# Activation tiles of an attention pass: loaded as f32 and cast on VectorE instead of cast by the DMA queue

**Profiler page.** How to read it: one execution, slowest core, us unless ns; L and a number is a source line. 1 busy time by engine, 2 the same in 40 slices (tenths; PEclk the granted TensorE clock), 3 DMA queues, 4 the chain that set the end, 5 groups by cost and what they waited for, 6 DMA issues and landing times.

```text
span 1004.3 us, 12256 instructions; the slowest of 8 cores (997.6 to 1004.3 us)
## 1 busy us (share of the span) xinstructions
PE 929.7 (93%) x4263; PEld 416.0 (41%) x4349; DVE 430.9 (43%) x705; ACT 286.4 (29%) x438; POOL 13.1 (1%) x28
## 2 busy tenths in 40 slices
PE   3699899999999989999998999999899999989998
PEld 0244344444444434443443444444344444434443
DVE  1343224123322275167328517732751773384064
ACT  2476221421114501620450152044015204401300
POOL 1000000000000000000000000000000000000000
PEclk9799999999999999999999999999999999999999
DMA  9379999209240002100300310130021011002002
GB/s 174 64 124 146 174 198 159 42 10 159 43 168 1 1 1 97 71 1 38 130 1 1 122 47 1 43 126 1 1 110 59 1 43 42 1 1 84 2 0 85
DMA packets 10523, 64.47 MB, mean 64 GB/s; under 512 B 2144, under 2 KB 2400, under 8 KB 6880
## 3 DMA queue, kind: packets, MB, share of 16 engines
q0 software_dynamic: 3456, 28.38, 17.1%
q1 hardware_dynamic: 7008, 35.30, 9.4%
HBM read 75.28 MB, written 16.78 MB: 92 GB/s over the span
## 4 chain that ended last, share of the span: by engine, by line
PE 75%; DVE 12%; DMA 5%; issue 5%; ACT 3%; DVEq 0%; ACTq 0%; POOLq 0%
PE pb L399 21%; PE pb L313 15%; PE pb L428 13%; PE pb L442 11%; PE pb L249 6%; PE pb L267 4%; DMA WQb<-WQ 4%; DVE cumS L622 3%; DVE yn L594 3%; PE pb L408 3%; DVE cumS L633 3%; DMA x<-xT 1%; PE pb L438 1%; ACT L806 1%; PE pb L413 1%
## 5 line engine op out<-in xcount | busy, mean ns | idle before, releaser
L428 PE MATMUL pb<-yn,R1Tb 128*128 128x512 bf16 x500 | 121.0, 381 | 16.4 <-DVE cumS L633 15.5
L442 PE MATMUL pb<-P,UO 128*128 128x512 bf16 x503 | 120.3, 379 | 1.4 <-DVE cumS L633 0.8
L399 PE MATMUL pb<-yn,AhF 128*128 128x512 bf16 x503 | 120.0, 379 | 1.5 <-DVE R1Tb L540 1.1
L399 PE MATMUL pb<-yn,AhI 128*128 128x512 bf16 x502 | 120.4, 379 | 0.7
L806 ACT ACTIVATE hsb<-pb,r1bS 128x512 bf16<-128x512 f32 x128 | 87.5, 687 | 102.2 <-PE pb L399 98.4
L622 DVE TENSOR_TENSOR_SCAN cumS<-onesCol,carry,pb 128x512 f32<-128x512 f32 x56 | 71.5, 1276 | 33.7 <-PE pb L428 33.7
L806 ACT ACT_TABLE_LOAD x8 | 10.3, 1283 | 262.9 <-PE pb L399 262.9
L428 PEld LDWEIGHTS pb<-yn,R1Tb 128*128 128x128 bf16 x512 | 47.3, 98 | 77.7 <-issue 26.2
L614 DVE TENSOR_TENSOR ybuf<-ybuf,pb 128x512 f32<-128x512 f32 x56 | 38.5, 688 | 86.5 <-PE pb L413 82.1
L669 DVE TENSOR_SCALAR lgsb<-pb,bias 16x512 bf16<-16x512 f32 x8 | 5.9, 739 | 161.8 <-PE pb L408 161.8
L399 PEld LDWEIGHTS pb<-yn,AhF 128*128 128x128 bf16 x512 | 50.0, 98 | 60.9 <-issue 1.7
(11 more groups left out here) (162 smaller groups left out, 897.3 us busy)
## 6 DMA issues: line engine op xcount, KB each, us to landing
ybuf<-xT SPq DMA_DIRECT2D x8, 2048.0 KB, 8.4
outT<-ybuf SPq DMA_DIRECT2D x32, 512.0 KB, 2.6
x<-xT POOLq DMA_DIRECT2D x8, 1024.0 KB, 13.0
Ub<-U POOLq DMA_DIRECT2D x1, 2048.0 KB, 25.4
WOTb<-WOT POOLq DMA_DIRECT2D x1, 2048.0 KB, 37.0
R1Tb<-R1T POOLq DMA_DIRECT2D x1, 2048.0 KB, 48.5
WQb<-WQ POOLq DMA_DIRECT2D x1, 2048.0 KB, 36.8
WINTb<-WINT POOLq DMA_DIRECT2D x1, 2048.0 KB, 22.1
```

What stands on the lines that cost most here:

```text
L399: i = e.matmul(bank[n % 2], w[:, c * D + jc * 128:c * D + (jc + 1) * 128], rch(yn[s % 2], c), start=(c == 0), stop=(c == NCH - 1))
L428: i = e.matmul(bank[k], w[:, c * KR + (kc % 4) * 128:c * KR + (kc % 4 + 1) * 128], rch(yn[s % 2], c), start=(c == 0), stop=(c == NCH - 1))
L442: i = e.matmul(bank[k], UO[:, kc * D + dc * 128:kc * D + (dc + 1) * 128], rch(P2, kc), start=False, stop=(kc == NCH - 1))
```

**Starting point.**

- time, median of 3 runs: 1004.11 us (1002.61 to 1005.14)
- profiled execution: time, span of its slowest core: 1006.06 us, 1004.3 us
- busy in the span: TensorE 929.7 us (93%), VectorE 430.9 us (43%), ScalarE 286.4 us (29%), GpSimd 13.1 us
- queue of GpSimd (casting): 28.38 MB, 17.1% of the DMA engines' span
- queue of the sync engine: 35.30 MB, 9.4%
- x tile of the attention pass, 1024 KB of bf16, casting queue: 13.0 us from issue to landing, median of 8
- x tile of the main pass, 2048 KB of f32, sync queue: 8.4 us, median of 8
- DMA engines busy, 40 to 110 us: 0.74
- DMA engines busy, 110 to 148 us: 1.00

**Reference program.**

```python
x = x + attn(layernorm(x))      # channel attention, 8 heads of 16 channels
x = x + ffn(layernorm(x))

# attn(x)
xn = x * rsqrt(mean(x * x) + 1e-6) * norm_weight
q, k, v = split(xn @ w_qkv.T)                 # w_qkv [384, 1024]
sim = l2norm(q) * exp(temperature) @ l2norm(k).T   # per head 16 x 16, sums over all tokens
out = (softmax(sim) @ v) @ w_out.T

# ffn(x)
Q, K = x @ W_Q.T, x @ W_K.T
invQ, invK = Q @ W_inv.T, K @ W_inv.T
# branch(Qs, Ks, V, W, U): (Qs V) * cumsum(Ks W) * softmax(gelu(Qs r1) r2) -> U, over n
out = branch(Q, K, ...) + alpha * branch(invQ, invK, ...)
return out @ W_O.T
```

**Change tried.** The DMA of an x tile goes to the sync engine's queue and brings f32 (2048 KB instead of 1024 KB written) into `xf`, three buffers that lie over `AhF`, `AhI` and `AvFI`, weights that are made only later. VectorE casts it to bf16 into `x16`, now three buffers; ScalarE squares the f32 tile. The first cast stands ahead of the preparation of `wqc`, the second behind it, and the cast of tile t+2 ahead of the variance of t+1 and the evictions of t. `W_QKV` is loaded behind the first x tile. GpSimd's queue holds weights alone and starts when the first x tile has landed. `qk`, `trs` and `nsqj` are moved, so that `WQb` can be loaded once `wqc` is done.

```diff
--- before.py
+++ after.py
@@ -130,8 +130,8 @@
 
     AhF = sb("AhF", [128, NCH * D], BF16)
     AhI = sb("AhI", [128, NCH * D], BF16)
-    AvF = sb("AvF", [128, NCH * KR], BF16)
-    AvI = sb("AvI", [128, NCH * KR], BF16)
+    AvFI = sb("AvFI", [128, 2 * NCH * KR], BF16)
+    AvF, AvI = AvFI[:, 0:NCH * KR], AvFI[:, NCH * KR:2 * NCH * KR]
     R1Tb = nc.alloc_sbuf_tensor("R1Tb", [128, NCH * D], BF16)
     Bfi = R1Tb.ap()
     R1Tb = R1Tb.ap()
@@ -201,13 +201,14 @@
     Mb = at("Mb", [128, NCH * D], BF16, 48 * KB)
     Cb = at("Cb", [128, NCH * KR], BF16, 48 * KB)
 
-    x16 = [at(f"x16_{i}", [128, NCH * TILE], BF16, (48 + 8 * i) * KB) for i in range(4)]
-    xsq = at("xsq", [128, NCH * TILE], BF16, 80 * KB)
-    wqc = at("wqc", [128, NCH * 384], BF16, 88 * KB)
-    wqf = at("wqf", [128, NCH * 384], F32, 36 * KB)
-    qk = [at(f"qk{i}", [128, 2 * TILE], BF16, (32 + 2 * i) * KB) for i in range(2)]
-    trs = [at(f"trs{i}", [128, 1024], BF16, (36 + 2 * i) * KB) for i in range(2)]
-    nsqj = at("nsqj", [128, TILE], BF16, 40 * KB)
+    xf = [AhF.bitcast(F32), AhI.bitcast(F32), AvFI.bitcast(F32)]
+    x16 = [at(f"x16_{i}", [128, NCH * TILE], BF16, (48 + 8 * i) * KB) for i in range(3)]
+    xsq = at("xsq", [128, NCH * TILE], BF16, 72 * KB)
+    wqf = at("wqf", [128, NCH * 384], F32, 32 * KB)
+    wqc = at("wqc", [128, NCH * 384], BF16, 80 * KB)
+    qk = [at(f"qk{i}", [128, 2 * TILE], BF16, (86 + 2 * i) * KB) for i in range(2)]
+    trs = [at(f"trs{i}", [128, 1024], BF16, (90 + 2 * i) * KB) for i in range(2)]
+    nsqj = at("nsqj", [128, TILE], BF16, 94 * KB)
     woutb = at("woutb", [128, D], BF16, 48 * KB)
     maskS = at("maskS", [128, 128], F32, 50 * KB)
     simsb = at("simsb", [128, 128], F32, 51 * KB)
@@ -231,7 +232,7 @@
         "ld_wqkv", "ld_gamma", "ld_temp", "ld_mask", "ld_identf", "ld_r1b", "ld_r2b", "ld_eb",
         "ld_alpha", "ld_alpha16", "ld_nvinv", "ld_identb", "ld_wout", "ld_R2", "ld_Esel", "ld_bT",
         "ld_U", "ld_WOT", "ld_WQ", "ld_R1T", "ld_WINT", "ld_Vf", "ld_Vix", "ld_WIN", "ld_Wiy",
-        "ld_WK", "ld_Wf", "x_in0", "x_in1", "x_in2", "x_in3", "y_in0", "y_in1", "y_in2", "out_st",
+        "ld_WK", "ld_Wf", "x_in0", "x_in1", "x_in2", "a_cast", "y_in0", "y_in1", "y_in2", "out_st",
         "consts", "wq_g", "wq_mean", "wq_c", "a_negm", "a_msq", "a_sq", "a_m2", "a_var", "a_ln", "a_s",
         "a_qkv", "a_ev", "a_tr", "a_trs", "a_gram", "a_nsq",
         "eth", "n_sum", "n_sqrt", "n_max", "n_rec", "n_scl", "t_rk", "rk_row", "t_col", "colsb",
@@ -251,10 +252,10 @@
 
         def a_stats(t):
             b0 = 2 * (t % 2)
-            e.wait_ge(S[f"x_in{t % 4}"], 16 * (t // 4 + 1))
+            e.wait_ge(S["a_cast"], t + 1)
             if t >= 2:
                 e.wait_ge(S["a_var"], t - 1)
-            column_sums(b0, negid, x16[t % 4], S["a_negm"])
+            column_sums(b0, negid, x16[t % 3], S["a_negm"])
             e.wait_ge(S["a_sq"], t + 1)
             column_sums(b0 + 1, invd, xsq, S["a_msq"])
 
@@ -265,7 +266,7 @@
                     e.wait_ge(S["a_ev"], g - 1)
                 for c in range(NCH):
                     i = e.matmul(bank[4 + g % 2], wqc[:, c * 384 + oc * 128:c * 384 + (oc + 1) * 128],
-                                 rch(x16[t % 4], c), start=(c == 0), stop=(c == NCH - 1))
+                                 rch(x16[t % 3], c), start=(c == 0), stop=(c == NCH - 1))
                 i.then_inc(S["a_qkv"], 1)
 
         def a_transpose(t):
@@ -489,6 +490,14 @@
                          (epsA, EPS_LN * EPS_RMS), (epsB, EPS_LN), (wfm, 0.0), (bO, 0.0)):
             i = e.memset(ap_, val)
         i.then_inc(S["consts"], 1)
+
+        def a_cast(t):
+            e.wait_ge(S[f"x_in{t % 3}"], 16 * (t // 3 + 1))
+            if t >= 3:
+                e.wait_ge(S["a_qkv"], 3 * (t - 2))
+            e.tensor_copy(x16[t % 3], xf[t % 3]).then_inc(S["a_cast"], 1)
+
+        a_cast(0)
         e.wait_ge(S["ld_wqkv"], 16)
         e.wait_ge(S["ld_gamma"], 16)
         for c in range(NCH):
@@ -524,8 +533,11 @@
                 e.wait_ge(S["a_gram"], t - 1)
             e.tensor_copy(trs[t % 2], bank16[6]).then_inc(S["a_trs"], 1)
 
+        a_cast(1)
         a_var(0)
         for t in range(NT):
+            if t + 2 < NT:
+                a_cast(t + 2)
             if t + 1 < NT:
                 a_var(t + 1)
             a_qkv(t)
@@ -705,10 +717,10 @@
 
     def scalar_program(e):
         def a_sq(t):
-            e.wait_ge(S[f"x_in{t % 4}"], 16 * (t // 4 + 1))
+            e.wait_ge(S[f"x_in{t % 3}"], 16 * (t // 3 + 1))
             if t >= 1:
                 e.wait_ge(S["a_msq"], t)
-            e.activation(xsq, x16[t % 4], AF.Square).then_inc(S["a_sq"], 1)
+            e.activation(xsq, xf[t % 3], AF.Square).then_inc(S["a_sq"], 1)
 
         def a_scale(t):
             e.wait_ge(S["a_negm"], t + 1)
@@ -833,17 +845,30 @@
             e.copy(wfm[0:16, :], bank16[2][0:16, 0:TILE]).then_inc(S["wfm"], 1)
 
     def sync_program(e):
-        for dst, name in ((wqf, "wqkvT"), (gammaS, "gamma"), (tempS, "temp"), (identf, "ident"),
-                          (alphaS, "alpha"), (alpha16, "alpha16"), (r1bS, "r1b"),
+        def x_load(t):
+            if t >= 3:
+                e.wait_ge(S["a_cast"], t - 2)
+                e.wait_ge(S["a_sq"], t - 2)
+            e.dma_start(out=xf[t % 3], in_=dx[t * 128:(t + 1) * 128, :]).then_inc(S[f"x_in{t % 3}"], 16)
+
+        e.dma_start(out=gammaS, in_=dw["gamma"]).then_inc(S["ld_gamma"], 16)
+        e.dma_start(out=tempS, in_=dw["temp"]).then_inc(S["ld_temp"], 16)
+        x_load(0)
+        e.dma_start(out=wqf, in_=dw["wqkvT"]).then_inc(S["ld_wqkv"], 16)
+        x_load(1)
+        x_load(2)
+        for dst, name in ((identf, "ident"), (alphaS, "alpha"), (alpha16, "alpha16"), (r1bS, "r1b"),
                           (r2bS, "r2b"), (ebS, "eb"), (nvinvS, "nvinv")):
-            key = {"wqkvT": "ld_wqkv", "ident": "ld_identf"}.get(name, "ld_" + name)
+            key = {"ident": "ld_identf"}.get(name, "ld_" + name)
             e.dma_start(out=dst, in_=dw[name]).then_inc(S[key], 16)
+        for t in range(3, NT):
+            x_load(t)
 
         def load(s):
             e.dma_start(out=ybuf[s % 3], in_=dx[s * 128:(s + 1) * 128, :]).then_inc(S[f"y_in{s % 3}"], 16)
 
         e.wait_ge(S["a_qkv"], 3 * NT)
-        e.wait_ge(S["a_sq"], NT)
+        e.wait_ge(S["a_msq"], NT)
         e.dma_start(out=maskS, in_=dw["mask"]).then_inc(S["ld_mask"], 16)
         load(0)
         e.wait_ge(S["fold_mm"], FOLD["BF"])
@@ -864,28 +889,16 @@
         def load(dst, name, key):
             e.dma_start(out=dst, in_=dw[name]).then_inc(S[key], 16)
 
-        def x_load(t):
-            if t >= 4:
-                e.wait_ge(S["a_qkv"], 3 * (t - 3))
-                e.wait_ge(S["a_sq"], t - 3)
-            e.dma_start(out=x16[t % 4], in_=dx[t * 128:(t + 1) * 128, :]).then_inc(S[f"x_in{t % 4}"], 16)
-
-        for t in range(4):
-            x_load(t)
-            if t == 0:
-                load(identb, "ident", "ld_identb")
-        for t in range(4, NT):
-            x_load(t)
+        load(identb, "ident", "ld_identb")
+        e.wait_ge(S["x_in0"], 16)
         load(Ub, "U", "ld_U")
         load(WOTb, "WOT", "ld_WOT")
         load(bTb, "bT", "ld_bT")
         load(R1Tb, "R1T", "ld_R1T")
+        e.wait_ge(S["wq_c"], NCH)
+        load(WQb, "WQ", "ld_WQ")
         e.wait_ge(S["a_qkv"], 3 * NT)
-        e.wait_ge(S["a_sq"], NT)
         load(woutb, "woutT", "ld_wout")
-        e.wait_ge(S["a_gram"], NT)
-        e.wait_ge(S["a_nsq"], 2 * NT)
-        load(WQb, "WQ", "ld_WQ")
         load(R2b, "R2", "ld_R2")
         load(Eselb, "Esel", "ld_Esel")
         e.wait_ge(S["t_bO"], 2)
```

**Outcome.** The kernel now needs 4.2% more time.

The changed kernel takes 1046.76 us (median of 4 runs, 1046.44 to 1047.82) against 1004.62 us of the kernel before on the same chip: a ratio of 1.0421, 95% interval 1.0405 to 1.0436. It is 42 us slower, far outside the predicted range.

A forecast was written before the change was run, and what follows sets the result against it. TensorE, all but saturated from 40 us on, was taken to bound the kernel, until the loop with the cast sets the pace before about 150 us. Terms 10 + 1 - 4.2 - 1, about +6 us, gave 1010 us, range 1000 to 1020.

The forecast's parts named there:

- The direction: Whole kernel: slower by over 0.3% at chance 0.67, within 0.3% at 0.17, faster by over 0.3% at 0.16.
- the loop on VectorE: Variance to next variance, once a tile, every 9.3 us: the added cast makes it 1.7 us longer, setting the pace.
- the two queues' competition: While x tiles load: the queues compete for them, against engines 74% busy from 40 to 110 us; 1 us added.
- The casts: VectorE, ahead of the variance: about 2.2 us each, six in the steady part of the pass, 10 us added.
- The folds: Start of the folds: TensorE's two waits for weights, 4.2 us together, should go.
- The start: First x tile lands 4 to 5 us sooner, W_QKV and second tile come after it; 1 us gained.
- The sum: Whole kernel: 10 + 1 - 4.2 - 1, about +6 us.
- The way named as the strongest to the other side: Early first tiles bring q, k and v forward 8 us, casts cost only 5 us; it ends near 997 us.

**Why the prediction was wrong.**

The prediction was 1010 us, about 6 us slower; the kernel became 42 us slower. The direction was right, and the loop on VectorE was read rightly. The step that failed is the price of the two queues' competition: 1 us in the sum, and it measured about 38.

**Main cause, missed.** The prediction priced the competition at 1 us, from the DMA engines' mean busy share of 74% between 40 and 110 us. It measured 38.75 us: with the weights held back until the last x tile had landed, and nothing else altered, the kernel took 1008.01 us instead of 1046.76 (38.3 us by the ratios to the kernel before, uncertain by about 3). The mean share said that there was room for all bytes in the pass; it did not say which bytes come first. In the kernel before, x and the weights stood in one queue, x first. The change puts x in the sync engine's queue and leaves the weights in GpSimd's, the casting queue, and two queues take turns, one packet (a row of a tile) each: from 61 to 66 us the changed kernel moved 50 packets of weights and 50 of its small loads. That made two costs:

- A casting packet of a weight took 1.40 us of an engine against 0.67 us of an x packet, so an x tile took 18.6 us to land after the one before it (31.8 to 50.4 us), for a TensorE that had used one in 9.3 us. With the weights' packets a quarter as large, in the same order, the kernel took 1020.25 us.
- Seven small loads of 0.1 MB in all stood in the sync queue between tiles 2 and 3. Each of their packets paid the turn of a weight's packet, so tile 3 landed at 88.6 us, 38 us after tile 2. With them moved behind the x tiles the kernel took 1032.96 us, 13.8 us less. Without weights in flight they cost little where they stand: the 1008.01 us is with them there.

The trace of the kernel before had this already. Its small loads stood alone in the sync queue while x came in the casting queue. From 20 to 26 us the two moved equal counts, and x had nearly all of the engines' time:

```profile
q0 software_dynamic: 133, 0.96, 98.0%
q1 hardware_dynamic: 132, 0.04, 4.7%
```

So 0.5 KB of alpha took 28.8 us to land there. With x on the side of the small loads and the weights on the other, the same turns worked against x. The prediction took a mean share of all engines instead of these counts.

The Trainium skill, page "DMA: Bandwidth & Descriptors", section "Queues, rings and completion order", states that each DMA engine goes round robin between the queues it has work for, packet by packet. The trace agrees on the turns: 55 and 55, 50 and 50, and with the quarters 712 and 711. It differs on what a packet is: the section has about 9 to 17 descriptors in a packet, while here the equal counts are of single rows, and a row of 256 bytes had the same turn as one of 16 KB.

**Granted clock.** While it starved, TensorE was also granted less: a mean of 0.67 from 51 to 81 us and of 0.57 from 81 to 101 us, after waits of up to 27.4 us, against 0.98 from 40 to 110 us before. Eight matmuls of q, k and v took 3.57 us at 92 us and 1.89 us at 105 us, after it had risen. This is part of the 38.75 us, and a small one, since TensorE had little to do until tile 3 came: the round of the loop from 90.84 to 104.07 us, at whose start the granted clock was 0.50 (90 to 98 us; of the two levels the lower, 1.2 GHz), took 13.2 us instead of 11.24, 2 us more. With the weights held the clock was 0.99 from 40 to 118 us.

**The casts, right.** The loop is the chain that closes once a tile: variance on VectorE, Ln and Exp and the square on ScalarE, column sums and transposes on TensorE, their copy on VectorE, and the next variance, with the cast ahead of it. The prediction had the cast at 2.2 us from two shorter operations of the kernel before; it took 2.29. It had 1.7 us more in each of six rounds of the loop, 10 us in all; the rounds went from 9.3 to 11.24 us, 1.9 us each, and with the weights held the pass from its first matmul of q, k and v to its last Gram product was 79.7 us (39.1 to 118.8) against 69.5 us before (40.1 to 109.55): 10.2 us. That the loop set this pace, and not VectorE's total work, was shown by putting the cast behind the variance: 10.42 us a round, and 1003.25 us in all instead of 1008.01. The prediction did not see the next limit. With the cast out of the loop a round is still 1.1 us longer than before, in the main because the first eviction of q stands behind the cast and TensorE waits 1.0 us for it; the pass was still 75.5 us (39.1 to 114.6). The Trainium skill, page "VectorE: DVE Perf Modes", section "The perf-mode tier table", has a copy of f32 in SBUF at two elements a cycle, 1227 ns for 2048 columns on trn2; the trace agrees, a little under twice that for twice the columns: 2.29 us for 4096, here with bf16 written.

**The folds, right, a little small.** The folds are the stage of TensorE products on weights behind the pass. The prediction gave back 4.2 us there, TensorE's two waits for weights. The waits went, and from the last Gram product to the last copy of a fold it was 191.3 us (159.2 to 350.4) against 197.2 us before (109.55 to 306.8), 5.9 us less. The 1.7 us over the forecast are in the first product after the longer wait, before and after the change:

```profile
112.89 12.21 PE L313 MATMUL pb<-WOTb,Ub 128*128 128x512 bf16 x47 [2.95 <-DMA WOTb<-WOT]
159.49 10.52 PE L314 MATMUL pb<-WOTb,Ub 128*128 128x512 bf16 x48
```

Before, this stretch ran at a granted clock of 0.66 from 113 to 118 us, behind the wait of 2.95 us; without the wait the same matmuls took 1.69 us less.

**The start.** It gave 1 us in the forecast. Tile 0 landed at 13.3 us instead of 16.0, 2.7 us sooner and not 4 to 5. Tile 1 came at 31.8 us, and q, k and v began at 43.2 us instead of 40.1: 3 us lost. With the weights held they began at 39.1 us, and the 1 us was there.

**The sum.** Without its 1 us for the queues the prediction's sum was 10 - 4.2 - 1 = 4.8 us. With the weights held back, so that the queues did not compete in the pass, the parts measured 10.2 for the pass, -5.9 for the folds and -1.0 for the start, 3.3 together, and the whole was 3.4 us slower than before (1008.01 against 1004.62). So the forecast was near on all but the term of the queues. With the cast behind the variance as well, the kernel took 1003.25 us, which cannot be told from the kernel before (ratio 0.9992, 0.9980 to 1.0003). The way named as the strongest to the other side, q, k and v 8 us earlier, was not there in any run: the earliest start was 39.1 us, 1 us sooner.

**What to carry to other kernels.**

In these runs order inside one DMA queue was a priority; two queues had none and shared by packet, so work moved to a second queue must be priced by the packets of both: share of x = its packet's time over the sum of the two (here 0.67 of 0.67 + 1.40 us, a third). Look for equal packet counts in the trace before the change. Keep small loads out from between the transfers that an engine waits for when another queue moves large packets, and start bulk loads when the critical ones have landed. Before a new operation goes into an in-order program, follow the loop that closes through it across the engines, and put it behind the member that others wait for.

**What the runs showed of the hardware.**

- Two busy queues moved the same number of packets, from 50 and 50 to 712 and 711, though a packet's engine time ranged from 0.02 us (0.015 x 5 x 16 / 55, small loads from 56 to 61 us) to 1.5 us (1.056 x 5 x 16 / 55, weights in the same stretch). The widest gap read with both at work was 94 packets of weights to 84 of the sync queue, from 20 to 32 us of the changed kernel. Where one queue ran out of work the counts part, as from 78 to 81 us (25 and 247).
- It holds in both directions: with the small loads of the sync queue moved away, and while the casting queue was at a load of 256-byte rows, the sync queue got 96.7% of the engines at 115 packets each.
- In the changed kernel a load of 0.5 KB took 57.8 us to land and one of 4 KB took 72.9 us, behind three x tiles and W_QKV in the sync queue and against weights in the other; in the kernel before they took 28.8 and 32.3 us.
- A cast of 128 x 4096 from f32 to bf16 in SBUF took 2.28 to 2.30 us on VectorE.
